# Branch order, the place of masks and lower keys, and an FFN loop over pairs in a fused attention and FFN kernel

## The edit

On every engine the test is turned round: the narrow path is the first body of the branch, and the second phase (the FFN) is written into both bodies. On VectorE `stage_low` is split: the two mask operations become `stage_masks` and run in the first unit of a tile, and the lower keys run in the fourth unit just before `take_keys`. TensorE's FFN loop has two tiles in its body.

```diff
@@ every engine (here TensorE)
-            with pe.If(spread > 0):
+            with pe.If(spread < 1):
+                phase1(1)
+                phase2()
+            with pe.Else():
                 phase1(WMAX)
-            with pe.Else():
-                phase1(1)
...
@@ TensorE
+            def phase2():
                 ffn(0, behind=0)
                 ffn(1, behind=1)
-            with pe.Fori(2, T - 1) as t:
-                ffn(t)
+                with pe.Fori(1, T // 2 - 1) as i:
+                    ffn(2 * i)
+                    ffn(2 * i + 1)
+                ffn(T - 2)
                 ffn(T - 1, last=True)
...
@@ VectorE
-                def stage_low(i):
+                def stage_masks(i):
-                    off = first_key(i)
                     nc.vector.tensor_scalar(mask4[:, KW:2 * KW], iota[:, 0:KW], seg_hi[W][:, bass.ds(i, 1)], NEG, ALU.is_gt, ALU.mult).then_inc(S["mask_parts"], 1)
                     nc.vector.tensor_scalar(maskt[:, :], iota[:, 0:KW], seg_lo[W][:, bass.ds(i, 1)], NEG, ALU.is_lt, ALU.mult).then_inc(S["mask_parts"], 1)
+                def stage_low(i):
+                    off = first_key(i)
                     dve.wait_ge(S["key_hi"], 2 * i + 2)
                     low(st_kk[:, 1, :], kv_cT[:, bass.ds(off, KW)], 4, st_kk[:, 0, :]).then_inc(S["key_low"], 1)
                     for n in range(2):
...
                         if W == 1 and ends:
+                            stage_low(i + 1)
                             take_keys(i + 1)
                         if W == 1 and u == 1 and not last:
                             norm(i + 1, S["rstd_ready"], S["xn_ready"])
-                        if W == 1 and u == 2 and not last:
-                            stage_low(i + 1)
+                        if W == 1 and u == 0 and not last:
+                            stage_masks(i + 1)
                         dve.wait_ge(S["exp_done"], U + 1)
...
                 if W == 1:
+                    stage_masks(0)
                     stage_low(0)
                     take_keys(0)
```

More of the change, by code:

```diff
@@ L352, in phase1, with turn_h @@
                 tile(T - 1)
+            def phase2():
+                sp.wait_ge(S["ql_done"], T * NG)
+                sp.wait_ge(S["qr_done"], T * NG)
+                sp.dma_start(ob_sb, out_b.partition_broadcast(P)).then_inc(S["bias_ld"], 16)
+                def turn_h(t, n):
+                    sp.wait_ge(S["hq_ready"], 2 * t + n + 1)
+                    wait(sp, S["down_half"], 2 * t - 1 + n)
+                    sp.dma_start_transpose(hqT[:, 8 * n:8 * n + 8, :], hq16[:, 1024 * n:1024 * n + 1024]).then_inc(S[f"hqT_ready{n}"], 16)
+                for t in range(T - 1):
+                    for n in range(2):
+                        turn_h(t, n)
             sp.wait_ge(S["uqk_ps"], NG)
@@ L356, in _ @@
             spread = sp.value_load(flag_i[0:1, 0:1], min_val=0, max_val=4 * T)
-            with sp.If(spread > 0):
+            with sp.If(spread < 1):
+                phase1(1)
+                phase2()
+            with sp.Else():
                 phase1(WMAX)
-            with sp.Else():
-                phase1(1)
[L362 to L374, removed]
+                phase2()
         @block.tensor
@@ L678, in ffn, with phase2 @@
                     down(t - 1, 0)
+            def phase2():
+                ffn(0, behind=0)
+                ffn(1, behind=1)
+                with pe.Fori(1, T // 2 - 1) as i:
+                    ffn(2 * i)
+                    ffn(2 * i + 1)
+                ffn(T - 2)
+                ffn(T - 1, last=True)
+                down(T - 2, 1)
+                turn_last()
+                down(T - 1, 0, last=True)
+                down(T - 1, 1, last=True)
             pe.wait_ge(S["flag_ready"], 1)
             spread = pe.value_load(flag_i[0:1, 0:1], min_val=0, max_val=4 * T)
-            with pe.If(spread > 0):
+            with pe.If(spread < 1):
+                phase1(1)
+                phase2()
+            with pe.Else():
                 phase1(WMAX)
-            with pe.Else():
-                phase1(1)
-            ffn(0, behind=0)
-            ffn(1, behind=1)
-            with pe.Fori(2, T - 1) as t:
-                ffn(t)
[L691 to L695, removed]
+                phase2()
         @block.scalar
@@ L932, in ffn, with phase2 @@
                     xqT_out(t + 1)
+            def phase2():
+                ffn(0, 0, first=True)
+                ffn(1, 1)
+                with act.Fori(1, T // 2 - 1) as i:
+                    ffn(2 * i, 0)
+                    ffn(2 * i + 1, 1)
+                ffn(T - 2, 0)
+                ffn(T - 1, 1, last=True)
+                act.wait_ge(S["sh_done"], T)
+                nc.scalar.activation(h_sb[1][:, 0:1024], h_sb[1][:, 0:1024], ACT.Identity, scale=sh, bias=magic[:, 2:3]).then_inc(S["last_round0"], 1)
+                act.wait_ge(S["last_turn"], 1)
+                act.wait_ge(S["down_half"], 2 * T - 3)
+                nc.scalar.activation(hqT[:, 0:8, :], ps_tr[0][:, :].bitcast(F16).rearrange("p (k n) -> p k n", k=8),
+                                     ACT.Copy, bias=-QBIAS).then_inc(S["last_hqT0"], 1)
             act.wait_ge(S["flag_ready"], 1)
             spread = act.value_load(flag_i[0:1, 0:1], min_val=0, max_val=4 * T)
-            with act.If(spread > 0):
+            with act.If(spread < 1):
+                phase1(1)
+                phase2()
+            with act.Else():
                 phase1(WMAX)
[L938 to L953, removed]
+                phase2()
         @block.gpsimd
@@ L1128, in ffn, with phase2 @@
                 x_bias(t)
+            def phase2():
+                ffn(0, stores=False, first=True)
+                ffn(1, stores=False)
+                with pool.Fori(2, T - 2) as t:
+                    ffn(t)
+                ffn(T - 2, norms=False)
+                ffn(T - 1, turn=False, norms=False)
+                scatter_y(T - 2)
+                pool.wait_ge(S["y_ready"], T)
+                nc.gpsimd.indirect_dma_start(y, bass.IndirectOffsetOnAxis(ap=idx[:, T - 1:T].bitcast(U32), axis=0),
+                                             y_sb, None).then_inc(S["stored"], 16)
+                pool.wait_ge(S["stored"], 16 * T)
             pool.wait_ge(S["flag_ready"], 1)
             spread = pool.value_load(flag_i[0:1, 0:1], min_val=0, max_val=4 * T)
-            with pool.If(spread > 0):
+            with pool.If(spread < 1):
+                phase1(1)
+                phase2()
+            with pool.Else():
                 phase1(WMAX)
[L1134 to L1147, removed]
+                phase2()
         @block.vector
@@ L1380, in windows @@
                     nc.vector.tensor_tensor(mask[:, :], mask[:, :], maskt[:, :], ALU.add).then_inc(S["win_ready"], 1)
+                def stage_masks(i):
+                    nc.vector.tensor_scalar(mask4[:, KW:2 * KW], iota[:, 0:KW], seg_hi[W][:, bass.ds(i, 1)], NEG, ALU.is_gt, ALU.mult).then_inc(S["mask_parts"], 1)
+                    nc.vector.tensor_scalar(maskt[:, :], iota[:, 0:KW], seg_lo[W][:, bass.ds(i, 1)], NEG, ALU.is_lt, ALU.mult).then_inc(S["mask_parts"], 1)
                 def stage_low(i):
                     off = first_key(i)
-                    nc.vector.tensor_scalar(mask4[:, KW:2 * KW], iota[:, 0:KW], seg_hi[W][:, bass.ds(i, 1)], NEG, ALU.is_gt, ALU.mult).then_inc(S["mask_parts"], 1)
-                    nc.vector.tensor_scalar(maskt[:, :], iota[:, 0:KW], seg_lo[W][:, bass.ds(i, 1)], NEG, ALU.is_lt, ALU.mult).then_inc(S["mask_parts"], 1)
                     dve.wait_ge(S["key_hi"], 2 * i + 2)
@@ L1660, in ffn, with phase2 @@
                     norm_x(t + 2)
+            def phase2():
+                ffn(0, 0, ended=0)
+                ffn(1, 1, ended=1)
+                with dve.Fori(1, T // 2 - 1) as i:
+                    ffn(2 * i, 0)
+                    ffn(2 * i + 1, 1)
+                ffn(T - 2, 0, norms=False)
+                ffn(T - 1, 1, turn=False, norms=False)
+                dve.wait_ge(S["sh_done"], T)
+                nc.vector.tensor_scalar(h_sb[1][:, 1024:2048], h_sb[1][:, 1024:2048], sh, QMAGIC, ALU.mult, ALU.add).then_inc(S["last_round1"], 1)
+                finish(T - 2)
+                scale_o(T - 1)
+                dve.wait_ge(S["last_turn"], 2)
+                nc.vector.tensor_scalar(hqT[:, 8:16, :], ps_tr[1][:, :].bitcast(F16).rearrange("p (k n) -> p k n", k=8),
+                                        -QBIAS, None, ALU.add).then_inc(S["last_hqT1"], 1)
+                finish(T - 1)
             dve.wait_ge(S["flag_ready"], 1)
             spread = dve.value_load(flag_i[0:1, 0:1], min_val=0, max_val=4 * T)
-            with dve.If(spread > 0):
+            with dve.If(spread < 1):
+                phase1(1)
+                phase2()
+            with dve.Else():
                 phase1(WMAX)
[L1666 to L1683, removed]
+                phase2()
```

## What the kernel has to compute

```
q_c, kv_c = layernorm(x) @ W_dq, ctx @ W_kvc
scores = (q_nope . k_nope + rope(q_rope) . rope(k_rope)) * scale
good   = (k_ids <= seg_id) & (k_ids >= seg_id - 8)
attn   = softmax(where(good, scores, -1e30))
x = x + (attn @ v) @ W_o
h = silu(bit_linear(layernorm(x), gate_w, gate_b)) * bit_linear(layernorm(x), val_w, val_b)
x = x + bit_linear(h, out_w, out_b)
```

## Baseline

| | us |
|---|---|
| time, median of 3 runs (750.07 to 752.67) | 750.37 |
| profiled execution, its own time | 750.37 |
| its span | 748.5 |
| TensorE matmul busy | 679.0 (91%) |
| VectorE busy | 587.7 (79%) |
| ScalarE busy | 494.7 (66%) |
| GpSimd busy | 346.7 (46%) |

### One profiled run, no edit

One profiled execution on the slowest core, in us unless ns is written; L12 is line 12 of the kernel. 1 busy time (PEld: TensorE's weight loads), 2 busy tenths in 40 slices (PEclk: granted clock), 3 DMA queues, 4 the chain that ended last, 5 costly groups with the idle time before them and its releaser, 6 DMA issues.

```text
span 748.5 us, 17549 instructions
## 1 busy us (share of the span) xinstructions
PE 679.0 (91%) x5800; PEld 417.0 (56%) x5818; DVE 587.7 (79%) x1375; ACT 494.7 (66%) x1145; POOL 346.7 (46%) x568
## 2 busy tenths in 40 slices
PE   3873869999999999989999999999899999999994
PEld 1442357766766766756766766766644444444442
DVE  6677678878878878978878878878768888888863
ACT  0656456666666757657877877877747667677671
POOL 2044135664564664644664664564422342433422
PEclk9986799999999999999999999999999999999999
DMA  9987014244244244335154144244212232232322
GB/s 301 350 266 220 8 22 127 38 133 126 43 126 125 51 128 115 55 114 128 36 133 127 37 132 127 45 126 124 39 33 57 60 81 56 70 74 64 73 62 51
DMA packets 121108, 76.40 MB, mean 102 GB/s; under 512 B 103408, under 2 KB 106608, under 8 KB 120944
## 3 DMA queue, kind: packets, MB, share of 16 engines
q1 hardware_dynamic: 117744, 65.50, 34.1%
q0 software_dynamic: 3328, 10.49, 4.5%
HBM read 47.08 MB, written 4.19 MB: 68 GB/s over the span
## 4 chain that ended last, share of the span: by engine, by line
PE 33%; issue 20%; POOL 17%; DVE 13%; ACT 11%; SPq 2%; DMA 1%; POOLq 0%; ACTq 0%; DVEq 0%
PE bank L642 14%; PE bank L654 7%; POOL tA L1023 4%; POOL pr_all L1054 4%; POOL qrt L1026 3%; ACT pr_all L849 3%; PE bank L564 3%; ACT win L818 2%; POOL cs_sb L997 2%; DVE mx L1461 2%; PE bank L473 2%; DVE tB L1428 2%; DVE win L1435 2%; DMA vo<-in_ctxT 1%; PE bank L637 1%
## 5 line engine op out<-in xcount | busy, mean ns | idle before, releaser
L564 PE MATMUL bank<-vo,win 128*128 128x512 f16 x768 | 176.2, 379 | 0.3 <-DVE win L1435 0.2
L849 ACT ACTIVATE pr_all<-bank,nm,factors 128x96 f32<-128x96 f32 x256 | 107.0, 427 | 92.2 <-DVE nm L1464 92.2
L564 PEld LDWEIGHTS bank<-vo,win 128*128 128x128 f16 x768 | 73.1, 98 | 76.6 <-DVE win L1435 0.5
L1023 POOL TENSOR_TENSOR tA<-tA,tB 128x256 f32<-128x256 f32 x64 | 50.0, 781 | 141.0 <-DVE tB L1428 141.0
L642 PE MATMUL bank<-tern,xnT 128*128 128x512 bf16 x496 | 112.6, 379 | 2.3 <-issue 2.2
L1435 DVE TENSOR_TENSOR win<-bank,win 128x512 f16<-128x512 f32 x64 | 44.3, 692 | 58.6 <-ACT win L818 58.6
L1058 POOL TENSOR_TENSOR psplit<-pr_all,psplit 128x384 f16<-128x384 f32 x64 | 58.6, 916 | 50.0 <-ACT psplit L824 50.0
L642 PEld LDWEIGHTS bank<-tern,xnT 128*128 128x128 bf16 x512 | 47.5, 98 | 60.1 <-issue 7.2
L512 PE MATMUL bank<-qcs,projw 128*128 128x128 f16 x768 | 76.6, 222 | 0.0
L1610 DVE SCALAR_TENSOR_TENSOR vo<-bank,small,vo 128x512 f32<-128x512 f32 x64 | 46.6, 748 | 26.9 <-ACT vo L912 15.7
L654 PE MATMUL bank<-tern,vo 128*128 128x512 bf16 x254 | 59.9, 379 | 1.0 <-ACT vo L952 1.0
(11 more groups left out here) (244 smaller groups left out, 1596.3 us busy)
## 6 DMA issues: line engine op xcount, KB each, us to landing
stage<-in_gate SPq DMA_DIRECT2D x16, 512.0 KB, 4.1
stage<-in_val SPq DMA_DIRECT2D x16, 512.0 KB, 4.8
stage<-in_outw SPq DMA_DIRECT2D x16, 512.0 KB, 5.6
vo<-in_ctxT SPq DMA_DIRECT2D x4, 1024.0 KB, 10.7
tern<-in_wo SPq DMA_DIRECT2D x1, 4096.0 KB, 24.2
stage<-in_uqT SPq DMA_DIRECT2D x1, 1536.0 KB, 14.9
x_all<-in_itok SPq DMA_DIRECT2D x1, 1024.0 KB, 5.7
pt_sb<-psplit SPq DMA_TRANSPOSE x64, 3.1
```

Of the source, the lines that this page charges most:

```text
L564: mm = nc.tensor.matmul(ps_out[:, :], ol[u % 2][:, q, j, :], vo[:, h, w, :], start=(h + w + q == 0), stop=(h == H - 1 and w == 1))
L849: ins = nc.scalar.activation(pr[u % 2][:, j * KW:(j + 1) * KW], ps_s[u % 2][:, j * KW:(j + 1) * KW], ACT.Exp, scale=sexp, bias=nm[u % 2][: ...
L1023: nc.gpsimd.tensor_tensor(tA[:, :, :], tA[:, :, :], tB[:, :, :], ALU.add).then_inc(S["rope_sum"], 1)
```

## A guess before measuring

The prediction took TensorE to set the pace in attention. From 750.4 us it added 11 for the new place of keys and masks, took off 3 for the branch and 0.5 for the FFN loop: 758 us, range 745 to 767.

## On the chip

Slower: a run takes 0.75% more time than it did.

The changed kernel took 757.28 us (median of 5 runs, 755.41 to 759.64) against 751.5 us for the kernel before (median of 5 runs): a ratio of 1.0075, 95% interval 1.0059 to 1.0092, so about 5.8 us slower. The profiled execution of after took 755.41 us with a span of 753.6.

A forecast was written before the change was run, and what follows sets the result against it.

The forecast's parts named there:

- The main step: Attention, fourth unit: VectorE is already late there, so the lower keys add 0.6 to 1.1 us of TensorE wait a tile.
- the terms for the branch and for the loop over pairs: Branch: 3 of 6.49 us idle before TensorE's first product come back; FFN pair loop: at most 1 us, counted as half.
- one statement: Attention, third unit, from which work is taken: it has no such TensorE wait as the fourth unit.
- The step: The prediction's reasoning on each change: lower keys 0.6 to 1.1 us a tile, masks 0 to 0.4, branch 3 us back.
- The forecast for the place: Attention, lower keys in fourth unit and masks in first: likeliest 0.75 us a tile over 15 tiles, about 11 us lost.
- the sum: Whole kernel: 750.4 + 11 for the place - 3 for the branch - 0.5 for the pair loop, about 758 us.

## Review

### Why the prediction was right

The forecast was 758 us, slower by 7.5; the measured time is 757.28 us, slower by 5.8. The main step held; the terms for the branch and for the loop over pairs were off in size, one at the end was missing, and one statement was too strong. That the times differ by only 0.7 us is in part luck, as the last paragraph of this section shows.

**Main cause: the lower keys in the fourth unit.** The step said that TensorE sets the pace of the attention phase, that it already waits for VectorE at the end of the fourth unit, and that work put there would become TensorE's wait. That is what happened. With the branch order and the pair loop kept, moving only the lower keys from the third to the fourth unit raised the time from 744.44 to 754.06 us, 9.6 us, while the wait at the start of a tile, in the tiles read, went from 0.64 to 1.35 us. The new place of keys and masks alone, put into the kernel before, took 763.39 us against 750.83, 12.6 us more. The forecast for the place was 0.75 us a tile, about 11 us; between the traces of before and after it was 0.72 a tile, 10.8 us. Against the kernel with the branch order and the pair loop alone the same stretch of tiles lost 12.0 us (410.65 to 422.69). About one of these comes from the first unit of the ninth tile, 6.54 us there, but 7.54 before and 7.95 after: the granted clock in 11 us around its start was 1.00 in that kernel and 0.84 in the other two. Why it differed is not shown.

The step counted 0.6 to 1.1 us of the 1.27 us of lower keys moved as new wait, since some would hide; the fourth unit grew by about 0.7 us on average. The hiding can be read. Before, the lower query ended 0.29 us after a GpSimd operation, the scaling of the probabilities, that had started ahead of it (434.08 against 433.79) and took 1.02 us; after, it met the tail of that operation only, ended 0.28 us after it (408.06 against 407.78) and took 0.63 us. Where no GpSimd operation ran beside it, at 412.62 us of before, it took 0.42 us. The Trainium skill, "SBUF — State Buffer", section "SBUF: two separate sides", says that a VectorE operation with two SBUF inputs and a GpSimd operation that reads SBUF share a port pair, which the one that starts first holds for its whole instruction while the other blocks. By that rule the query's end hangs on GpSimd's end, and the trace agrees: it comes 0.29 and 0.28 us behind it.

**The masks.** The step gave them 0 to 0.4 us a tile in the first unit. They lengthened it by 0.16 us. The third unit became 0.18 us shorter as soon as either masks or keys left it, so the statement that the third unit has no wait was too strong: no row names a wait there, yet there was 0.18 us to gain, which the sum put at nothing. The trace of before shows where: VectorE's lower query there ended at 427.38 us (426.75 and 0.63) and TensorE's next mask product started at 427.53, 0.15 us behind it. That is as close as at the wait that the changed kernel names ahead of its second unit, 0.14 us (414.88 and 415.02). Masks in the first unit and keys in the third took 745.62 us, against 744.44 with both in the third. With the keys in the fourth unit, where the 0.18 us is gained already, moving the masks too cost 2.6 us.

**The branch: right sign, half the size.** The step took 3 of the 6.49 us of idle time as the price of the jump to the second body; no row showed that share. TensorE's idle time fell to 0.61 us, so 5.9 us were the price, and with branch order and pair loop alone the kernel took 744.44 us against 750.83. The idle time goes with the order: 6.5 and 6.8 us in the two traces with the narrow path second, 0.6 us in all four with it first. The table of engine activity shows a second part. Before and after, 66 to 82 us: the columns are the stretch, its length, busy us of each engine, granted clock, share of the DMA engines, GB/s.

```profile
66.00:82.00 16.00, 5.92 (x14) 2.82 (x12) 8.43 (x31) 7.78 (x14) 3.12 (x6) 0.60 0.45 147
```

```profile
66.00:82.00 16.00, 11.81 (x50) 6.39 (x50) 13.04 (x34) 11.63 (x21) 2.74 (x6) 0.79 0.38 139
```

The granted clock, a mean of stretches at 1.2 and 2.4 GHz, is 0.60 with the idle time and 0.79 without, and the first 16 products took 9.93 us and 9.40 us.

What the idle time was is argued, with the traces to support it. From 70.6 to 77 us the DMA queues of before carried instruction code, while TensorE stood still:

```profile
q14 instruction: 3, 0.02, 1.2%
q8 instruction: 1, 0.02, 1.0%
```

Three of these four packets went between 74 and 75 us, 2 us ahead of the first product. The changed kernel carried two from 70.2 to 77 us, while TensorE worked. From 64 to 77 us both traces with the narrow path second show eight such packets, the four with it first one or two. Which engine a packet was for is not shown. The Trainium skill, "Runtime: NRT & Kernel Launch", section "Instruction fetch mechanics", says that a taken branch to code outside the loaded window forces a fetch by DMA before the engine can go on. That fits the idle time and the packets; no run here delayed or spared the fetch by itself.

**The missing term: the end.** With the narrow path first, every engine has the other body still behind it when it is done, and the sum had no term for that. The span ended 7.9 us after the last scatter in place of 7.1, and the same 7.9 us stands in the traces of all three experiments with that order, 7.1 us in the one with the old order. That the jump over the other body is the cause is argued: in the last microseconds of the changed kernel, from 748 us on, code is fetched (the first number is the packets), where the kernel before fetched none from 741 us to its end:

```profile
q14 instruction: 2, 0.02, 1.2%
```

**The loop over pairs.** The step counted half a microsecond; the FFN took 163.85 us in place of 163.88. The named idle time fell from 2.2 to 1.1 us, but the phase did not get shorter.

In all: 11 - 3 - 0.5, a loss of 7.5 us, was forecast. The two profiled executions show 10.8 for the tiles, -6.4 up to the second unit of the first tile, about -0.1 for the rest and +0.8 at the end. The runs show 12.6 for the place alone and -6.4 for branch order and pair loop with the end included, together 6.2, and 5.8 was measured for the whole change. So the place was taken 1.6 us too low and the gain of the other part 2.9 too low, and the two misses partly cancel. The forecast also started from 750.4 us, while the later runs of the kernel before gave 751.5. The sign and the main cause were right for the stated reason; the closeness of 0.7 us was luck in part.

### What to carry to other kernels

Before moving work from one stage of a busy helper engine to another, look up at which stage the engine that sets the pace already waits for the helper: in this kernel all that work in the stage without a named wait cost at most 0.18 us a pass, while the 1.27 us of lower keys in the stage with one lengthened it by about 0.7 us a pass. A change of several parts can hide a gain: here the branch order, with a pair loop that shortened nothing, was worth 6.4 us and was buried under 12.6 us from the other part, which only separate runs show. Where a kernel chooses between two bodies, it is worth trying the body that usually runs first, and idle time for no named reason ahead of the first instruction behind the branch is the row to look for.

### What was not expected of the hardware

A branch to the second body cost TensorE 5.9 us of its 6.49 us of idle time, while the loops' back edges leave no such gap: TensorE goes from tile to tile of the FFN with 0.16 us of idle time at most. The other side of the same order showed as 0.8 us at the very end, which the jump over a body there explains, though no run shows that apart. And 1.33 us of work put into a unit of VectorE lengthened that unit by only 0.62 us, as two later operations, the mask addition and the lower query, ran beside less of GpSimd's work and took 0.20 and 0.63 us in place of 0.73 and 1.02.
